# Layer 1's weighted sum in whole fp32, two 64-column tiles of the array at a time

## The chip, the cores and the metric

The kernel runs on one core of a Trainium2 chip. The metric is the device time of one execution in microseconds (us), median of several runs.

A core has a matrix engine (TensorE; PE in the profile, its weight loads PEld), a vector engine (VectorE, DVE), an activation engine (ScalarE, ACT), a general engine (GpSimd, POOL) and a queue that issues DMAs (SyncE, SP). Each runs its own list of instructions in order, and they wait for each other by semaphores.

## The reference

Two layers of attention over an image of 128 channels and 64 x 64 = 4,096 positions, for a batch of 4. Layer 0 is a group norm and a softmax attention with a residual, and its output is layer 1's input. Layer 1, cut to what matters:

```python
xf = x.reshape(b, c, n)                                  # 128 x 4096
theta = einsum('oc,bcn->bon', theta_w, xf) + theta_b     # 64 x 4096
phi   = einsum('oc,bcn->bon', phi_w, xf) + phi_b         # 64 x 4096
g     = einsum('oc,bcn->bon', g_w, xf) + g_b             # 64 x 4096
scores = einsum('bci,bcj->bij', theta, phi)              # 4096 x 4096
attention = softmax(scores, axis=-1)
out = einsum('bci,bij->bcj', g, attention)               # 64 x 4096
out = einsum('oc,bcn->bon', W_w, out) + W_b
return x + out.reshape(b, c, h, w)
```

The change is in the line `out = einsum('bci,bij->bcj', g, attention)`, the weighted sum: for each column j it sums over all rows i. Note that the softmax runs along j, and the sum over i, so the softmax's factor of row i can be put on g's column i instead of on the probabilities.

## The kernel before

**Groups, quarters, tiles.** The 4 batches run one after the other. In each, layer 0 goes through 8 groups of 512 positions, then layer 1 through 8 groups of 512 rows i. A group of layer 1 has 4 quarters q of 1,024 columns j, and a quarter 4 tiles t of 128 rows: 16 score tiles of 128 x 1,024.

**The loop of layer 1** (`iteration_1` of each engine, 7 times a batch with sums, after one run without). It is a pipeline of two groups: while the scores of the next group are made, the probabilities of the group before are summed. PE makes a score tile by 4 fp32r matmuls (L683) into one of two score slots of PSUM, DVE takes its maximum (L1134), ACT writes the exponential into `work`, here `f[:, q, t, :]` (L881), and gives the slot free. Two more uses of the slots in each iteration are the next theta (PE L722, ACT L977, DVE L1080) and the next rows of g (PE L730, DVE L1257). At the end of a group a short chain over ACT, POOL and DVE makes the weights of the 512 rows (L992, L1550, L1272 to L1282).

**The weighted sum** (`sum_tile`). Its result, 128 rows by 1,024 columns of a quarter, is gathered in one of two PSUM pairs of banks (`pair[q % 2]`), and DVE adds it to `acc` (L1230, `add_sum`). The result has 64 rows of its own; the 128 rows of the pair hold two halves, and the last projection's weights stand twice (`wout`), so that it adds the halves up. There are two kinds of tile, by `KIND`:

- whole (the first two of each quarter, W): the stationary matrix is g times the weights in fp32, 64 columns, with 64 columns of zeros beside it; the moving one is the probabilities in fp32. Two matmuls of 512 columns (L760).
- split (the other two, P): g times the weights is taken apart by POOL into a high part rounded to fp32r and a low rest (L1512, L475, L1519), which stand side by side as 128 columns; ACT rounds the probabilities to a high part (L965, `hi_1`) and POOL takes the low rest (L1526, `lo`). Four fp32r matmuls (L769): both parts of the probabilities, two column halves each.

A tile of `work` is overwritten by the next group's exponential only after its sum (whole) or its low rest (split).

**What sets the order.** Each engine's order within a quarter is written out by hand, letter by letter. PE: S a score tile, P a tile of the sum, T theta, G g rows. ACT: E an exponential, H a high part, T theta, D the factors of the rows' weights. DVE: M a maximum, A the addition to `acc`, T and G as before, B the statistics of x, D, R, W the weights of the rows. POOL: G the weighting of g, L a low rest, R and T.

```python
PE_ORDER = ('SSPPSSPP', 'TPSSPPSSP', 'PSSPPSSP', 'PGSSPSSPP')
```

**The turn** between two batches (`turn`) has an order of its own on each engine (`PE_TURN` and so on). It mixes the sums of the last group (P, A), the output projection (O: PE L785, DVE L1330, then SP's store), the group norm's statistics of the next batch (M, E on PE, T, N on DVE), the folding of its gain into three weight matrices (F: DVE L1354 to L1356), and the projections and first scores of layer 0 (K, Q, V, S). The next x is loaded by SP after the last group's first quarter is summed (`end_of_batch`). The first turn has no sums, the last one only sums, additions and output projections.

Of the kernel before, what the change touches and what calls it, by code (L numbers as in the profile page):

```python
# [17 lines left out]
F32 = mybir.dt.float32  # L18
# [5 lines left out]
P = 128  # L24
B = 4
# [67 lines left out]
KIND = ('WWPP', 'WWPP', 'WWPP', 'WWPP')  # L93
HALVES = (slice(0, 2), slice(2, 4))
HL_RING = 4
FLAT = "".join(KIND)
IS_SPLIT = [k != "W" for k in FLAT]
N_SPLIT = sum(IS_SPLIT)
N_WHOLE = NQ * NT - N_SPLIT
N_BY = {k: FLAT.count(k) for k in "PD"}  # L100
assert N_SPLIT % HL_RING == 0


def split_at(n):

    turn, at = divmod(n, NQ * NT)
    return turn * N_SPLIT + sum(IS_SPLIT[:at])


def whole_at(n):  # L110

    turn, at = divmod(n, NQ * NT)
    return turn * N_WHOLE + at - sum(IS_SPLIT[:at])


def low_at(n):

    turn, at = divmod(n, NQ * NT)
    return turn * N_BY[FLAT[at]] + FLAT[:at].count(FLAT[at])


def is_split(n):

    return IS_SPLIT[n % (NQ * NT)]


def kind_at(n):

    return FLAT[n % (NQ * NT)]


FIRST_SPLIT = [k.count("W") for k in KIND]
MOST_SPLIT = NT - min(FIRST_SPLIT)
assert all(k[:w] == "W" * w and "W" not in k[w:] for k, w in zip(KIND, FIRST_SPLIT))

PE_ORDER = ('SSPPSSPP', 'TPSSPPSSP', 'PSSPPSSP', 'PGSSPSSPP')
# [5 lines left out]
ACT_ORDER = ('E0 E1 H6 E2 H7 E3'.split(),  # L144
             'T0 H6 E0 E1 E2 E3 H7'.split(),
             'H6 E0 E1 E2 E3 H7'.split(),
             'E0 E1 D0 E2 E3 D1 H6 H7'.split())
# [8 lines left out]
             'A2 G0 M0 M1 D0 M2 M3 R0 W0 D1 A3 R1 W1'.split())  # L156
# [56 lines left out]
def phi_use(c):  # L213
# [3 lines left out]

DONE_H = sum(q * NT + int(k[1:]) >= NQ * NT for q in range(NQ) for k in ACT_ORDER[q] if k[0] == "H")
DONE_L = {e: sum(q * NT + int(k[1:]) >= NQ * NT for q in range(NQ) for k in o[q] if k[0] == "L")
          for e, o in (("D", DVE_ORDER), ("P", POOL_ORDER))}  # L220
assert ACT_TURN.count("H") == N_SPLIT - DONE_H and POOL_TURN.count("L") == N_BY["P"] - DONE_L["P"]
SPLIT_TILES = [n for n in range(NQ * NT) if IS_SPLIT[n]]
POOL_TILES = [n for n in range(NQ * NT) if FLAT[n] == "P"]


# [15 lines left out]
def build(nc, x, out, w):  # L241
    with ExitStack() as ctx:
# [23 lines left out]
        spare = o + 2 * N  # L266
        assert spare + max(0, 2 * HL_RING - 2 * NQ) * QW <= 4 * L + 2 * N + RING * 4 * N
        homes = [2 * L + i * QW for i in range(2 * NQ)] + [spare + i * QW for i in range(2 * HL_RING - 2 * NQ)]
        homes = [r[:, a:a + QW] for a in homes]
        hlh, hll = [homes[2 * i] for i in range(HL_RING)], [homes[2 * i + 1] for i in range(HL_RING)]  # L270
        ghl = [r[:, o + i * N:o + (i + 1) * N].rearrange("p (t c) -> p t c", t=NT) for i in range(2)]
# [14 lines left out]
        gwh = [sb(f"g_whole{i}", [P, max(FIRST_SPLIT), P]) for i in range(2)]  # L286
# [74 lines left out]
        s_max1, s_hi1 = sem("max1"), sem("p1_hi")  # L361
        s_lo1 = {"D": sem("p1_lo_vector"), "P": sem("p1_lo_gpsimd")}
# [3 lines left out]
        s_gw, s_gt, s_gh, s_g = sem("g_whole_ready"), sem("g_weighted"), sem("g_hi"), sem("g_ready")  # L366
        s_masks, s_pick = sem("masks_ready"), sem("picks_ready")
        s_pvs = [sem(f"pv1_split{i}") for i in range(HL_RING)]
        s_pvf = sem("pv1_whole")
# [121 lines left out]
        def _(sp):  # L491
            for s in (*s_free, *s_oev, *s_pvs, *s_acc, s_h1, s_h2):
# [3 lines left out]
            sp.sem_inc(s_pv, PV_CREDIT)  # L496

# [80 lines left out]
        def _(pe):  # L578
# [125 lines left out]
            def iteration_1(b, g, has_pv):  # L704
# [29 lines left out]
                for q in range(1 if first_run else 0, NQ):  # L734
# [16 lines left out]
            def sum_tile(b, g, n):  # L751
                gi = Groups(pe, b, g, NG)
                q, t = n // NT, n % NT
                a = pair[q % 2]
                if t == 0:
                    pe.wait_ge(s_acc[q % 2], gi(2, CREDIT + q // 2))
                if not is_split(n):
                    pe.wait_ge(s_gw, gi(NQ, q + 1))
                    for c in range(2):
                        ins = mm(a[:, c * N:(c + 1) * N], gwh[q % 2][:, t, :],  # L760
                                 f[:, q, t, c * N:(c + 1) * N], start=(t == 0), stop=False)
                    ins.then_inc(s_pvf, 1)
                else:
                    m = split_at(n)
                    pe.wait_ge(s_g, gi(NQ, q + 1))
                    pe.wait_ge(s_lo1[kind_at(n)], gi(N_BY[kind_at(n)], low_at(n) + 1))
                    for part in (hlh, hll):
                        for c in range(2):
                            ins = mm(a[:, c * N:(c + 1) * N], ghl[q % 2][:, t, :],  # L769
                                     part[m % HL_RING][:, c * N:(c + 1) * N],  # L770
                                     start=False, stop=(t == NT - 1 and part is hll))
                    ins.then_inc(s_pvs[m % HL_RING], 1)

            def turn(b, first, more=True):
# [33 lines left out]
                for what in PE_TURN:  # L808
# [21 lines left out]
                    elif kind == "P" and not first:  # L830
                        if pvs % NT == 0 and pvs >= 2 * NT:
                            pe.wait_ge(s_ofr, last * NQ + OUT_CREDIT + pvs // NT - 1)
                        sum_tile(last, NG - 1, pvs)
# [31 lines left out]
        def _(act):  # L865
# [90 lines left out]
            def hi_1(b, g, n, first_run):  # L956

                gi = Groups(act, b, g, NG)
                q, t = n // NT, n % NT
                if q == NQ:  # L960
                    home = score_home(Uses(act, b, g, PER_G1), b, t, first_run)
                    act.wait_ge(home.s_free, home.given_up)
# [4 lines left out]
            def iteration_1(b, g, has_pv):  # L967
# [11 lines left out]
                def exp1(n):  # L979
# [5 lines left out]
                    elif has_pv:  # L985
                        act.wait_ge(s_lo1[kind_at(n)], gi(N_BY[kind_at(n)], low_at(n) + 1))
# [651 lines left out]
```

## Time and profile before

| | |
|---|---|
| time, median of 3 runs | 3189.78 us (3185.34 to 3190.25) |
| the profiled execution's own time | 3190.14 us |
| its span in the profile | 3188.2 us |
| busy: PE, DVE, ACT, POOL | 93%, 73%, 67%, 72% |
| mean granted clock of TensorE | 0.986 |

The profile is of one execution. Busy time is the union of an engine's instructions; the engine's idle time in a row is that just before the instruction, with what ended it behind an arrow. Matmuls are pipelined, and the ends of their rows are modelled, so that they overlap: the distance of starts tells more than the durations. "L760" is line 760 of the kernel. A whole-fp32 matmul appears as two records of weight load and matmul. DMA issues stand as SPq.

### The profile page before, as it was taken

How to read it: one execution, taken by the hardware profiler on the slowest of the kernel's cores; microseconds unless marked ns; L12 is line 12 of the kernel's file. 1: busy time of each engine (PE TensorE's matmuls, PEld its weight loads, DVE VectorE, ACT ScalarE, POOL GpSimd, SP SyncE). 2: the span in 40 equal slices, each digit the busy share in tenths (PEclk: the TensorE clock that was granted, in tenths of full speed). 3: DMA queues.
4: the chain of work that ended last, by engine and by line, in shares of the span. 5: the costliest groups of instructions: out<-in, count | busy, mean ns of one | idle time of the engine just before them, and what ended most of it. 6: DMA issues, size and time to landing. Idle time of an engine off the chain costs nothing.

```text
span 3188.2 us, 40022 instructions
## 1 busy us (share of the span) xinstructions
PE 2957.9 (93%) x11316; PEld 2066.3 (65%) x11316; DVE 2326.3 (73%) x2654; ACT 2149.6 (67%) x3269; POOL 2308.2 (72%) x1617
## 2 busy tenths in 40 slices
PE   6999998999899998999989999899988999989998
PEld 4777765665677776566567777566656777756664
DVE  5888876667688886666678888666667888866664
ACT  3777776776477776777557777677755777767774
POOL 1888886667388888666638988766663888876666
PEclk9999999999999999999999999999999999999999
DMA  4677750001477774000057777400015677730000
GB/s 112 159 165 171 165 131 17 13 13 37 119 167 167 169 169 112 14 13 13 33 138 166 171 164 171 94 13 13 13 53 138 159 167 170 165 85 13 13 14 32
DMA packets 313892, 311.83 MB, mean 98 GB/s; under 512 B 36706, under 2 KB 299490, under 8 KB 313826
## 3 DMA queue, kind: packets, MB, share of 16 engines
q1 hardware_dynamic: 312576, 310.78, 40.7%
q8 instruction: 33, 0.54, 0.1%
q10 hardware_dynamic: 1250, 0.23, 0.0%
q14 instruction: 33, 0.27, 0.0%
HBM read 25.66 MB, written 8.39 MB: 11 GB/s over the span
## 4 chain that ended last, share of the span: by engine, by line
PE 37%; POOL 28%; issue 15%; DVE 7%; SPq 6%; ACT 4%; DMA 2%; POOLq 0%; ACTq 0%; DVEq 0%
POOL operands_r L1452 20%; PE score_slot L683 11%; PE bank_pair L760 10%; SPq L534 6%; PE bank_pair L769 6%; POOL operands_r L1526 3%; ACT work L881 2%; PE score_slot L598 2%; DVE st L1134 2%; POOL work L1469 2%; DVE work L1128 2%; PE bank_pair L621 1%; PE score_slot L798 1%; POOL x_stage L1472 1%; POOL x_residual L1477 1%
## 5 line engine op out<-in xcount | busy, mean ns | idle before, releaser
L598 PE MATMUL score_slot<-operands_r 128*128 128x512 f32 x3072 | 796.7, 400 | 53.4 <-ACT work L870 44.2
L1452 POOL TENSOR_TENSOR operands_r<-acc,operands_r 128x1024 fp32r<-128x1024 f32 x256 | 608.6, 2396 | 295.2 <-ACT operands_r L893 294.6
L881 ACT ACTIVATE work<-score_slot,st 128x1024 f32<-128x1024 f32 x496 | 552.7, 1114 | 385.9 <-DVE st L1134 325.6
L1134 DVE TENSOR_REDUCE st<-score_slot 128x1 f32<-128x1024 f32 x496 | 590.2, 1221 | 302.5 <-PE score_slot L683 299.5
L1171 DVE TENSOR_REDUCE st<-score_slot 128x1 f32<-128x1024 f32 x496 | 596.5, 1210 | 212.9 <-PE score_slot L598 208.0
L1526 POOL TENSOR_TENSOR operands_r<-work,operands_r 128x1024 fp32r<-128x1024 f32 x256 | 602.7, 2377 | 202.0 <-ACT operands_r L965 202.0
L598 PEld LDWEIGHTS score_slot<-operands_r 128*128 128x128 f32 x3072 | 567.6, 190 | 233.9 <-ACT work L870 84.6
L870 ACT ACTIVATE work<-score_slot,st 128x1024 f32<-128x1024 f32 x512 | 567.6, 1109 | 203.0 <-DVE st L1171 145.2
L1452 POOL TENSOR_TENSOR operands_r<-work,operands_r 128x1024 fp32r<-128x1024 f32 x256 | 607.4, 2395 | 104.0 <-ACT operands_r L893 104.0
L1128 DVE STREAM_TRANSPOSE work<-work 128x1024 f32<-128x1024 f32 x512 | 619.8, 1228 | 15.4 <-ACT work L870 6.7
L683 PE MATMUL score_slot<-operands_r 128*128 128x512 f32 x1984 | 563.1, 419 | 35.8 <-ACT work L881 15.1
L683 PEld LDWEIGHTS score_slot<-operands_r 128*128 128x128 f32 x1984 | 364.4, 190 | 207.4 <-issue 72.7
L760 PE MATMUL bank_pair<-work,g_whole 128*128 128x512 f32 x1024 | 478.5, 596 | 19.3 <-POOL g_whole L1500 19.3
L621 PE MATMUL bank_pair<-operands_r 128*128 128x512 f32 x1024 | 428.1, 418 | 45.9 <-POOL operands_r L1452 45.9
L623 PE MATMUL bank_pair<-operands_r 128*128 128x512 f32 x1024 | 401.8, 392 | 0.0
L622 PE MATMUL bank_pair<-operands_r 128*128 128x512 f32 x1024 | 401.6, 392 | 0.0
L893 ACT ACTIVATE operands_r<-work 128x1024 fp32r<-128x1024 f32 x256 | 264.9, 1055 | 159.4 <-DMA work<-work 88.6
L893 ACT ACTIVATE operands_r<-acc 128x1024 fp32r<-128x1024 f32 x256 | 266.4, 1053 | 94.3 <-DMA acc<-work 92.0
L760 PEld LDWEIGHTS bank_pair<-work,g_whole 128*128 128x128 f32 x1024 | 191.1, 189 | 204.0 <-issue 189.2
L769 PE MATMUL bank_pair<-operands_r 128*128 128x512 f32 x1024 | 297.7, 423 | 3.5 <-POOL operands_r L1526 3.5
L965 ACT ACTIVATE operands_r<-work 128x1024 fp32r<-128x1024 f32 x256 | 261.4, 1048 | 26.9 <-PE bank_pair L769 26.9
L621 PEld LDWEIGHTS bank_pair<-operands_r 128*128 128x128 f32 x1024 | 193.2, 189 | 130.2 <-POOL operands_r L1452 49.9
(158 smaller groups left out, 2655.3 us busy)
## 6 DMA issues: line engine op xcount, KB each, us to landing
acc<-work SPq DMA_DIRECT2D x1024, 128.0 KB, 2.3
work<-work SPq DMA_DIRECT2D x1024, 128.0 KB, 2.4
work<-in_x SPq DMA_DIRECT2D x16, 512.0 KB, 5.6
x_residual<-in_x SPq DMA_DIRECT2D x16, 512.0 KB, 4.8
x_stage<-in_x SPq DMA_DIRECT2D x32, 256.0 KB, 2.8
x_stage<-x_residual SPq DMA_DIRECT2D x32, 256.0 KB, 2.3
out<-x_residual SPq DMA_DIRECT2D x16, 512.0 KB, 2.8
wk_sb<-wk_t ACTq DMA_DIRECT2D x1, 64.0 KB
```

Of the source, the lines that this page charges most:

```text
L598: ins = mm(s[:, c * N:(c + 1) * N], a[:, t * P:(t + 1) * P], kk[:, q * QW + c * N:q * QW + (c + 1) * N], start=first, stop=last)
L621: mm(ob, vh[:, c], pth[i][:, rows], start=(m == 0 and h == 0), stop=False)
L683: ins = mm(home.bank[:, c * N:(c + 1) * N], th[:, t * P:(t + 1) * P], ph[:, q * QW + c * N:q * QW + (c + 1) * N], start=first, stop=not first)
L760: ins = mm(a[:, c * N:(c + 1) * N], gwh[q % 2][:, t, :], f[:, q, t, c * N:(c + 1) * N], start=(t == 0), stop=False)
L870: act.activation(dst, home.bank[:, :], ACT.Exp, bias=nm, accum_out=z).then_inc(home.s_free, 1)
L881: act.activation(f[:, q, t, :], home.bank[:, :], ACT.Exp, bias=nm1[:, q, t:t + 1], accum_out=z1[:, q, t:t + 1]).then_inc(home.s_free, 1)
L893: act.activation(in_blocks(pth[i]), swapped_pair(n), ACT.Copy).then_inc(s_hid, 1)
L1128: dve.transpose(tile, tile).then_inc(s_tr, 1)
L1134: dve.tensor_reduce(nm1[:, q, t:t + 1], home.bank[:, :], AXX, ALU.max, negate=True).then_inc(s_max1, 1)
L1171: dve.tensor_reduce(dst, slot[u % 2][:, :], AXX, ALU.max, negate=True).then_inc(s_max, 1)
L1452: pool.tensor_tensor(in_blocks(ptl[i]), swapped_pair(n), in_blocks(pth[i].bitcast(F32)), ALU.subtract).then_inc(s_lod, 1)
L1526: pool.tensor_tensor(hll[m % HL_RING], f[:, q % NQ, t, :], hlh[m % HL_RING].bitcast(F32), ALU.subtract).then_inc(s_lo1["P"], 1)
```

## The change

- All 16 tiles of a group become whole. The high and low parts go, with ACT's `hi_1`, POOL's `lo` and `g_split`, their buffers and their letters H and L.
- `sum_tile` becomes `sum_pair`: two tiles of a quarter at once, the first into rows 0 to 63 of the pair of banks, the second into rows 64 to 127, each with a stationary matrix of 64 columns and no zeros. So the two halves that the projection adds up are now two sets of rows.
- The letter P stands for such a pair, two in a quarter, and G on POOL weights g for one pair.
- One semaphore (`s_pv1`) counts the pairs; an exponential waits for its pair, the addition for the quarter's second pair, and POOL's weighting for the pair that last used the buffer (two buffers of 4 tiles).
- The orders are written anew. On DVE, D1 moves ahead of W0; on POOL, T0 ahead of R0; in the turns the sums, the projections and the additions are ordered anew.

```diff
-PE_ORDER = ('SSPPSSPP', 'TPSSPPSSP', 'PSSPPSSP', 'PGSSPSSPP')
+PE_ORDER = ('SSPPSS', 'PTSSPSS', 'PSSPSS', 'PGSSPSS')
...
-ACT_ORDER = ('E0 E1 H6 E2 H7 E3'.split(),
-             'T0 H6 E0 E1 E2 E3 H7'.split(),
-             'H6 E0 E1 E2 E3 H7'.split(),
-             'E0 E1 D0 E2 E3 D1 H6 H7'.split())
+ACT_ORDER = ('E0 E1 E2 E3'.split(),
+             'T0 E0 E1 E2 E3'.split(),
+             'E0 E1 E2 E3'.split(),
+             'E0 E1 D0 E2 E3 D1'.split())
...
-             'A2 G0 M0 M1 D0 M2 M3 R0 W0 D1 A3 R1 W1'.split())
+             'A2 G0 M0 M1 D0 M2 M3 R0 D1 W0 A3 R1 W1'.split())
...
-POOL_ORDER = ('G0 L2 L3'.split(),
-             'G0 L2 L3'.split(),
-             'L2 G0 L3'.split(),
-             'L2 G0 L3 R0 T0 R1'.split())
+POOL_ORDER = ('G0 G1'.split(),
+             'G0 G1'.split(),
+             'G0 G1'.split(),
+             'G0 G1 T0 R0 R1'.split())
...
-PE_TURN = "P M P E P P P P O0 P F K0 P G O1 Q P P K1 K2 P P S0 K3 O2 P P P P S1 V0 O3 V1 S2 S3 V2 V3".split()
-ACT_TURN = "H H H R H H K0 Q K1 K2 H E0 K3 E1 V0 E2 V1 E3 V2 V3".split()
-DVE_TURN = "C T A0 N F B A1 G O0 K0 O1 Q K1 K2 A2 M0 O2 K3 A3 M1 R0 O3 V0 M2 R1 M3 R2 V1 V2 R3 V3".split()
-POOL_TURN = "G0 L L G1 L L L L L G2 G3 L".split()
+PE_TURN = "P M P E P F P O0 G K0 O1 K1 Q P K2 P S0 O2 K3 S1 P P V0 O3 S2 V1 S3 V2 V3".split()
+ACT_TURN = "R K0 K1 Q K2 E0 K3 E1 V0 V1 E2 E3 V2 V3".split()
+DVE_TURN = "C T N F B A0 G A1 K0 O0 K1 Q A2 K2 M0 O1 R0 K3 M1 A3 R1 O2 O3 V0 M2 V1 M3 R2 V2 R3 V3".split()
+POOL_TURN = "G0 G1 G2 G3 G4 G5 G6 G7".split()
...
-        gwh = [sb(f"g_whole{i}", [P, max(FIRST_SPLIT), P]) for i in range(2)]
+        gwh = [sb(f"g_whole{i}", [P, NT, CI]) for i in range(2)]
...
-            def sum_tile(b, g, n):
+            def sum_pair(b, g, j):
                 gi = Groups(pe, b, g, NG)
-                q, t = n // NT, n % NT
+                q, h = j // 2, j % 2
                 a = pair[q % 2]
-                if t == 0:
+                if h == 0:
                     pe.wait_ge(s_acc[q % 2], gi(2, CREDIT + q // 2))
...
+                pe.wait_ge(s_gw, gi(PV_PAIRS, j + 1))
+                for c in range(2):
+                    for u in range(2):
+                        ins = mm(a[u * CI:(u + 1) * CI, c * N:(c + 1) * N], gwh[q % 2][:, 2 * h + u, :],
+                                 f[:, q, 2 * h + u, c * N:(c + 1) * N], start=(h == 0), stop=(h == 1))
+                ins.then_inc(s_pv1, 1)
...
-            def g_and_low(b, g):
+            def weighted(b, g, j):
...
+                q, h = j // 2, j % 2
+                c = HALVES[h]
+                if q == 0:
+                    pool.wait_ge(s_w1[h], gi(1, 1))
+                pool.wait_ge(s_pv1, gi(PV_PAIRS, j + 1))
+                pool.tensor_tensor(gwh[q % 2][:, c, :], gsb[:, :].rearrange("p (t c) -> p t c", t=NT)[:, c, :],
+                                   wgt1[:, q, c].unsqueeze(2).broadcast_to([P, 2, CI]),
+                                   ALU.mult).then_inc(s_gw, 1)
```

## Rows read from the trace of the kernel before

**Rows 1.** The page: span, and busy time, share and instructions of each engine.
```profile
span 3188.2 us, 40022 instructions
...
PE 2957.9 (93%) x11316; PEld 2066.3 (65%) x11316; DVE 2326.3 (73%) x2654; ACT 2149.6 (67%) x3269; POOL 2308.2 (72%) x1617
```

**Rows 2.** Timeline of PE in layer 1: start us, us, engine, line, operation, count.
```profile
550.56 1.02 PE L722 MATMUL score_slot<-x_residual,wth_sb 128*128 x2
...
590.07 1.02 PE L722 MATMUL score_slot<-x_residual,wth_sb 128*128 x2
```

**Rows 3.** One such iteration: us, each engine's busy us (count), clock, DMA share, GB/s.
```profile
550.56:590.07 39.51, 38.71 (x140) 24.97 (x139) 27.06 (x33) 27.93 (x46) 27.48 (x31) 1.00 0.04 13
```

**Rows 4.** Timeline of PE, the same iteration, columns as in group 2.
```profile
551.42 1.88 PE L760 MATMUL bank_pair<-work,g_whole 128*128 128x512 f32 x4
...
571.04 1.00 PE L730 MATMUL score_slot<-wg_sb,x_stage 128*128 128x64 f32 x8
571.85 2.11 PE L683 MATMUL score_slot<-operands_r 128*128 128x512 f32 x8
...
578.00 1.98 PE L769 MATMUL bank_pair<-operands_r 128*128 128x512 f32 x8
```

**Rows 5.** Lines L760, L769: ns min/median/max of one, first and last start, forms.
```profile
L760 PE MATMUL bank_pair<-work,g_whole x1024: 590/592/1061, 503.1 to 3178.0; 128*128 128x512 f32 x171
...
L769 PE MATMUL bank_pair<-operands_r x1024: 387/389/1415, 509.2 to 3180.1; 128*128 128x512 f32 x171
```

**Rows 6.** Timeline of PE in layer 0, around a matmul on 64 rows.
```profile
217.50 1.52 PE L598 MATMUL score_slot<-operands_r 128*128 128x512 f32 x6
218.95 0.72 PE L639 MATMUL bank_pair<-weights_spread,pick_quarter 64*128 64x512 f32 x2
...
219.94 0.40 PE L622 MATMUL bank_pair<-operands_r 128*128 128x512 f32 x1
```

**Rows 7.** Lines of POOL and ACT, one iteration: count, busy us, mean ns, idle.
```profile
L1526 POOL TENSOR_TENSOR operands_r<-work,operands_r 128x1024 fp32r<-128x1024 f32 x8 | 18.9, 2376 | 6.0 <-ACT operands_r L965 6.0
...
L965 ACT ACTIVATE operands_r<-work 128x1024 fp32r<-128x1024 f32 x8 | 8.2, 1048 | 0.0
```

**Rows 8.** Timeline of ACT, PE and DVE around the score slots.
```profile
585.89 1.12 ACT L881 ACTIVATE work<-score_slot,st 128x1024 f32<-128x1024 f32 x1 [0.51 <-PE bank_pair L760]
...
587.25 1.16 PE L683 MATMUL score_slot<-operands_r 128*128 128x512 f32 x4 [0.46 <-ACT work L881]
...
588.44 1.23 DVE L1134 TENSOR_REDUCE st<-score_slot 128x1 f32<-128x1024 f32 x1 [0.39 <-PE score_slot L683]
...
591.22 0.68 ACT L977 ACTIVATE operands_r<-score_slot,fold 128x512 fp32r<-128x512 f32 x1
...
591.94 0.76 DVE L1080 SCALAR_TENSOR_TENSOR operands_r<-score_slot,fold,operands_r 64x512 fp32r<-64x512 f32 x1 [0.29 <-ACT operands_r L977]
```

**Rows 9.** The first turn with sums, columns as in group 3.
```profile
775.50:841.70 66.20, 56.79 (x211) 34.89 (x209) 42.29 (x52) 26.66 (x35) 26.62 (x28) 0.95 0.28 96
```

**Rows 10.** The same turn's timeline; last a line's durations as in group 5.
```profile
786.09 1.16 PE L769 MATMUL bank_pair<-operands_r 128*128 128x512 f32 x4 [0.99 <-POOL operands_r L1526]
...
787.28 1.29 SPq L500 DMA_DIRECT2D work<-in_x  x3
...
797.10 0.59 PE L821 MATMUL score_slot<-gn,wke_sb 128*128 128x1 f32 x2 [3.78 <-DVE wve_sb L1356]
...
L1354 DVE TENSOR_SCALAR wke_sb<-wk_sb,gn x4: 288/2336/2348, 21.3 to 2367.1; 128x128 f32<-128x128 f32 x4
```

**Rows 11.** Timeline of POOL, PE and DVE in the last turn.
```profile
3154.25 11.64 POOL L1526 TENSOR_TENSOR operands_r<-work,operands_r 128x1024 fp32r<-128x1024 f32 x5
...
3146.23 3.67 PE L760 MATMUL bank_pair<-work,g_whole 128*128 128x512 f32 x8 [2.31 <-POOL g_whole L1500]
...
3183.80 1.28 DVE L1330 SCALAR_TENSOR_TENSOR x_residual<-bank_pair,fold,x_residual 128x1024 f32<-128x1024 f32 x1 [2.08 <-PE bank_pair L785]
```

**Rows 12.** Timeline of PE's weight loads in layer 1.
```profile
538.25 1.79 PEld L769 LDWEIGHTS bank_pair<-operands_r 128*128 128x128 f32 x8
```

More of the change, by code:

```diff
@@ L88 @@
                 "D0 D1 D2 D3 Y1 Y2 Y3".split())
-KIND = ('WWPP', 'WWPP', 'WWPP', 'WWPP')
 HALVES = (slice(0, 2), slice(2, 4))
[L95 to L134, printed above, removed]
-PE_ORDER = ('SSPPSSPP', 'TPSSPPSSP', 'PSSPPSSP', 'PGSSPSSPP')
-ACT_ORDER = ('E0 E1 H6 E2 H7 E3'.split(),
-             'T0 H6 E0 E1 E2 E3 H7'.split(),
-             'H6 E0 E1 E2 E3 H7'.split(),
-             'E0 E1 D0 E2 E3 D1 H6 H7'.split())
+PV_PAIRS = NQ * 2
+PV1_CREDIT = PV_PAIRS // 2
+PE_ORDER = ('SSPPSS', 'PTSSPSS', 'PSSPSS', 'PGSSPSS')
[3 more added lines that the diff above has]
+             'E0 E1 D0 E2 E3 D1'.split())
 DVE_ORDER = ('M0 M1 M2 M3'.split(),
@@ L215, in phi_use @@
     return {0: U_PHI0, NQ - 1: U_BEGIN + BEGIN.index("phi")}.get(c, U_PHI1 + c - 1)
[L218 to L223, printed above, removed]
 U_TH, U_G = NT, (NQ - 1) * NT + 1
@@ L265, in build @@
         phh, phl = kh, kl
[L266 to L271, printed above, removed]
         f = sb("work", [P, NQ, NT, QW])
@@ L365, in build @@
             for n in ("nmin1", "efac1", "ez1", "zsum1", "zrec1", "wgt1")]
-        s_gw, s_gt, s_gh, s_g = sem("g_whole_ready"), sem("g_weighted"), sem("g_hi"), sem("g_ready")
+        s_gw = sem("g_weighted")
         s_masks, s_pick = sem("masks_ready"), sem("picks_ready")
-        s_pvs = [sem(f"pv1_split{i}") for i in range(HL_RING)]
-        s_pvf = sem("pv1_whole")
+        s_pv1 = sem("pv1_pair")
         s_acc = [sem(f"acc_added{i}") for i in range(2)]
@@ L491, in _ @@
         def _(sp):
-            for s in (*s_free, *s_oev, *s_pvs, *s_acc, s_h1, s_h2):
+            for s in (*s_free, *s_oev, *s_acc, s_h1, s_h2):
                 sp.sem_inc(s, CREDIT)
@@ L830, in turn @@
                     elif kind == "P" and not first:
-                        if pvs % NT == 0 and pvs >= 2 * NT:
-                            pe.wait_ge(s_ofr, last * NQ + OUT_CREDIT + pvs // NT - 1)
-                        sum_tile(last, NG - 1, pvs)
+                        if pvs % 2 == 0 and pvs >= 4:
+                            pe.wait_ge(s_ofr, last * NQ + OUT_CREDIT + pvs // 2 - 1)
+                        sum_pair(last, NG - 1, pvs)
                         pvs += 1
@@ L982, in exp1 @@
                     act.wait_ge(s_max1, gi(NQ * NT, NQ * NT + n + 1))
[L983 to L986 removed]
+                    if has_pv:
+                        act.wait_ge(s_pv1, gi(PV_PAIRS, PV1_CREDIT + n // 2 + 1))
                     exp_1(score_home(uses, b, n, first_run), n)
@@ L1030, in turn @@
                         continue
-                    if kind == "H" and not first:
-                        hi_1(last, NG - 1, his[0], False)
-                        his = his[1:]
-                    elif kind == "R":
+                    if kind == "R":
                         act.wait_ge(s_gm2, b + 1)
@@ L1562, in iteration_1 @@
                     for what in POOL_ORDER[q]:
-                        kind, i = what[0], q * NT + int(what[1])
+                        kind = what[0]
                         if kind == "G" and has_pv:
-                            weighted(q)
-                        if kind == "L" and (has_pv or i >= NQ * NT):
-                            lo(i)
+                            weighted(b, g, 2 * q + int(what[1]))
                         if kind == "T":
```

106 lines of the change are left out of this document (10 added, 96 removed).

## The prediction

> **What bounds the kernel now.** I read first the page's busy line [rows 1]: PE is busy 93% of the span, DVE, ACT and POOL about 70% each. The change touches layer 1 alone, so next came one steady iteration of it. Theta's matmul (L722) starts every 39.5 us [rows 2]; 7 such iterations a batch make 28, or 1,106 us of 3,188. In one, PE is busy 38.7 us, DVE 27.1, ACT 27.9, POOL 27.5, the clock granted in full [rows 3]: PE bounds it.
>
> PE's ends are modelled, so I count starts. Eight L769 matmuls (fp32r) last 1.98 us from the first start to the last end, one lasts 0.389: 1.59 / 7 = 0.227 us each. A whole-fp32 matmul is recorded as two instructions; four records of L760 last 1.88 us, one 0.592: 1.29 / 3 = 0.429 us a record, 0.858 a matmul [rows 4, 5]. So an iteration holds 64 score matmuls x 0.227 = 14.5 us, theta 0.86, g rows (L730, 571.04 to 571.85) 0.81, 8 whole tiles x 4 records x 0.429 = 13.7, 8 split tiles x 4 x 0.227 = 7.3: 37.2 us, and 2.3 us in which PE waits.
>
> **The change part by part.**
>
> *PE's work.* The 8 split tiles go (-7.3 us), and all 16 become whole: 16 x 4 = 64 records of 0.429 us, 27.5 us if they run one behind the other, against 21.0 for the sum now. What it gains hangs on two matmuls, in columns 0 to 63 and 64 to 127, running at once. No row of before shows it: its matmuls follow each other at 0.227 us or more [rows 4 to 6]. The bounds are 64 record times (nothing overlaps) and 32 (all does). I take a value between from the order of issue. Each matmul is two records on the same columns: u0 high, u0 low, u1 high, u1 low. If starts stay in order, as every row has them, u0 low waits for u0 high, u1 high starts with u0 low, u1 low with the next u0 high. A pair of tiles (8 records) takes 5 record times, not 4: 2.15 us; two adjacent pairs (in q = 0) 9. Per iteration 6 x 5 + 9 = 39 record times, 16.7 us.
>
> The Trainium skill (TensorE: Matmul & The Clock Gate, Part 3: Packing small matmuls) has three column tiles of 32 at 2.38 times one; at the same yield per tile two would give 1.59, an estimate, and the pair 2.16 us. No run here shows it; the sum would be the same.
>
> *Changing the array's shape.* The nearest row is L639, a matmul on 64 rows between others on 128. From the last L598 start before it (217.50 + 1.52 - 0.39 = 218.63) to the second start behind it (219.94) are 1.31 us for four matmuls that take 0.91 in a row: 0.40 us for going in and coming back [rows 6]. Half rows are not half columns; between 0 and 0.40 I take 0.40, since it is the only change of shape in the trace. The sum has 7 separate blocks an iteration: 2.8 us.
>
> *Waits of PE.* POOL's eight subtractions (18.9 us), its rounding and splitting of g, and ACT's eight roundings (8.2) go [rows 7]. ACT falls from 28 to 20 us, POOL from 27 to under 9, DVE keeps 27: none can bound a period of 36 to 39. The loop through the two score slots remains. From a waiting start of PE (587.25) to the maximum 1.19, maximum 1.23, then exp 1.12 and 0.24 to PE's next start: 3.8 us per use of a slot [rows 8]. Two score tiles and a pair need 1.82 + 2.15 + 0.40 = 4.4 us, so within a quarter the loop hides. It shows twice. At the iteration's end the order is now SS|SS, where eight L769 matmuls (1.8 us, at 578.00) lay between [rows 4]: 3.8 less the two tiles' 1.8 leaves 1.9 us. Behind theta the slot is held 0.86 + 0.3 to ACT's L977, 0.68, 0.76 on DVE and 0.2 to PE, 2.8 us [rows 8], while PE has theta, one score tile and 0.2 for the shape, 2.0: 0.8 us. Two restarts at 0.2 more: 3.1 us. New too: exp(0) waits for a whole pair where it waited for one tile; the second pair behind it covers that, and would cost under 1 us uncovered.
>
> *Iteration:* 14.5 + 0.86 + 0.81 + 16.7 + 2.8 + 3.1 = 38.8 against 39.5: -0.7 us, x 28 = -20 us.
>
> *The three turns between batches* last 66 us each, PE busy 57 [rows 9]. The sum there falls from 21.0 to 16.7 + 2.8, -1.5 us. DVE's folds of the gain (L1354 and two like it) take 2.34 us each beside POOL's streaming and 0.29 in the first turn, where there is no sum; PE waits 3.8 us for the last of them and 1.0 for a low part of POOL's [rows 10]. Those waits go: -5. Next late is PE itself with projections and layer 0's scores. -6.5 each, -20 us; bounds -2 (the sum's part and little else) and -13 (all of the turn's 9.4 us of idle, and the 3.3 that a granted clock of 0.95 takes [rows 9]). SP's load of x waits for the last group's first two pairs and is issued some 4 us earlier than now (787.28) [rows 10]; behind it on SP are the stores, which come later anyway.
>
> *The last turn* is a chain of POOL and PE: POOL's five subtractions in one piece alone last 11.6 us [rows 11]. Laid out anew with the same durations: first pair at 3146.2 as the first tile now, since both wait for POOL's weighting [rows 11]; four pairs in one block of 17 record times to 3153.7; two projections to 3157.4, addition 0 by then; two pairs, 4.1, to 3161.5; their sum 3162.9, the addition that frees the other pair of banks 3164.2; two pairs to 3168.8; sum 3170.2, projection 3172.2, addition 3173.8, and 3.1 for the store as now (the last addition ends at 3183.80 + 1.28 [rows 11], the span at 3188.2 [rows 1]): 3176.9 against 3188.2, -11 us.
>
> *Sum:* -20 - 20 - 11 = -51 on 3190.1 us (the profiled execution's own time, 1.9 above its span; the runs' median is 3189.8, so nothing is added): **3139 us**.
>
> **The rivals.**
>
> *Both streams fully at once* (32 record times, 13.7 us an iteration), if each column tile takes its next record from a queue of its own. Iteration 32.7 + 3.2 = 35.9 to 36.3; the slot loop (3.8 against 3.9 per two tiles) stops more. -3.3 x 28 = -92, turns -24, last -13: 3060 us. If the change of shape is free as well, 35.1 an iteration and 3030; free with 39 record times, 36.0 and 3060. Against: records start in order in every row; for: nothing in the trace forbids it.
>
> *The change doesn't do what it says, and slower:* the two columns of tiles run in turn, 64 record times: 14.5 + 1.7 + 27.5 + 2.8 + 3.1 = 49.6, +10.1 x 28 = +283; turns +4 each, last 0: 3485 us. For: no two matmuls overlap anywhere before, and half the array (L639) costs a matmul no less than the whole [rows 6]. Against: nothing but the different columns. It decides early: the change breaks even at about 43 record times, so at least a third of the 64 must be hidden.
>
> *Weight loads that can't hide.* Now loads lie under matmuls (eight loads of L769 take 1.79 us, the matmuls' own spacing [rows 12]). Were a load in one column tile to wait for the other tile's matmul, each record time would grow by up to 0.11, the gap between L639's two starts (0.72 - 0.39 = 0.33) and 0.227 [rows 6]: 39 x 0.11 = +4.2 an iteration, half that if 64 columns load in half the time. +1.4 to +3.5 x 28 = +39 to +98, the turns and the last one together -25 to -16: 3205 to 3270 us. The Trainium skill (the same page and section) says that loads overlap running matmuls only in another row group, and both tiles have all rows; by that rule this rival would hold. In the full array the trace disagrees, so I leave it a small chance.
>
> **How the numbers follow.** Forecast (in-order overlap) 0.50, its own range 3100 to 3175; full overlap or a free change of shape 0.20; in turn 0.17; uncovered loads 0.07; rest near no change 0.06. A measurement here tells 0.2% (6 us) from no change. Faster: 0.50 + 0.20 = 0.70; same 0.06; slower 0.17 + 0.07 = 0.24. The range leaves out the serial case and the upper half of the uncovered loads (0.2): 3030 to 3235.
>
> **What would show it.** Starts of the new matmuls: two within some 10 ns, then 0.43, five steps a pair (mine); pairs of starts at once, four steps (full); eight even steps (in turn); steps of 0.5 (loads). The first score matmuls behind a block: 0.2 late or not. Theta to theta 38.8, 36 or 49.6 us. PE waiting 1.9 us at the start of each iteration for exp of tile 14. The folds at 0.3 us in every turn. I am wrong if the clock falls in the new waits (now granted in full there [rows 3]), or if the turns' chain keeps its length.

## The result and the profile after

| | median us | range | runs |
|---|---|---|---|
| before | 3187.6 | 3185.0 to 3190.3 | 4 |
| after | 3060.6 | 3059.9 to 3065.2 | 4 |

Ratio 0.9609, 95% interval 0.9593 to 0.9624: 127 us faster, where 51 were forecast (3139 us). The time is that of the rival in which both streams overlap in full.

The page of after, the same lines as [rows 1]: POOL fell from 72% to 52% of the span, ACT from 67% to 62%; PE is at 92%, was 93%, of a shorter span.

```profile
span 3058.0 us, 38819 instructions
PE 2803.7 (92%) x11316; PEld 1789.8 (59%) x11316; DVE 2291.9 (75%) x2654; ACT 1895.3 (62%) x3013; POOL 1601.5 (52%) x1105
```

Two iterations, columns as in [rows 3]. The first takes 36.4 us at the full clock. The second has the same work and takes 37.7 at a granted clock of 0.95. Of the 24 intervals between thetas inside the loops, 17 are of the first kind (36.33 to 36.39), 7 of the second (37.72 to 37.75).

```profile
547.74:584.12 36.38, 34.05 (x140) 16.25 (x139) 26.84 (x34) 19.96 (x38) 5.33 (x14) 1.00 0.04 14
584.12:621.87 37.75, 35.52 (x141) 16.75 (x139) 26.84 (x34) 19.93 (x38) 5.33 (x14) 0.95 0.04 14
```

The timeline of PE in the first of them. Eight records of L705 last 1.94 us, where four of L760 lasted 1.88 [rows 4]; sixteen, which are two adjacent pairs, last 3.65. PE waits in two places of size: at 550.52 behind theta, at 574.13 for exp of tile 14.

```profile
548.74 1.20 PE L628 MATMUL score_slot<-operands_r 128*128 128x512 f32 x4
550.52 1.21 PE L628 MATMUL score_slot<-operands_r 128*128 128x512 f32 x4 [0.58 <-DVE operands_r L992]
551.66 1.94 PE L705 MATMUL bank_pair<-work,g_whole 128*64 128x512 f32 x8
...
570.29 2.22 PE L628 MATMUL score_slot<-operands_r 128*128 128x512 f32 x8
574.13 2.35 PE L628 MATMUL score_slot<-operands_r 128*128 128x512 f32 x8 [1.63 <-ACT work L816]
576.61 3.65 PE L705 MATMUL bank_pair<-work,g_whole 128*64 128x512 f32 x16
580.19 2.13 PE L628 MATMUL score_slot<-operands_r 128*128 128x512 f32 x8
```

The timeline again, in a window that holds only the first instants of one such block. Two records of 0.643 us each fit into 0.65: they start 7 ns apart.

```profile
563.51 0.65 PE L705 MATMUL bank_pair<-work,g_whole 128*64 128x512 f32 x2
```

### The profile page after: what moved, and what is told of

Read it like the earlier page. It is cut to its first block, busy times and chain, and to the rows that moved or that the text cites. A ratio compares the mean times of both kernels' runs of the same rounds, so it can differ in the third digit from the quotient of the medians.

```text
span 3058.0 us, 38819 instructions
## 1 busy us (share of the span) xinstructions
PE 2803.7 (92%) x11316; PEld 1789.8 (59%) x11316; DVE 2291.9 (75%) x2654; ACT 1895.3 (62%) x3013; POOL 1601.5 (52%) x1105
## 4 chain that ended last, share of the span: by engine, by line
PE 41%; POOL 25%; issue 15%; SPq 6%; DVE 6%; ACT 5%; DMA 2%; POOLq 0%; ACTq 0%; DVEq 0%
POOL operands_r L1354 20%; PE bank_pair L705 16%; PE score_slot L628 13%; SPq L479 6%; PE score_slot L543 3%; POOL work L1371 2%; DVE st L1046 2%; ACT work L816 1%; DVE operands_r L992 1%; DVE work L1040 1%; DMA acc<-work 1%; PE bank_pair L566 1%; PE bank_pair L568 1%; PE score_slot L667 1%; PE bank_pair L567 1%
## 5 line engine op out<-in xcount | busy, mean ns | idle before, releaser
L543 PEld LDWEIGHTS score_slot<-operands_r 128*128 128x128 f32 x3072 | 566.2, 189 | 236.3 <-ACT work L805 84.9
L1354 POOL TENSOR_TENSOR operands_r<-work,operands_r 128x1024 fp32r<-128x1024 f32 x256 | 608.2, 2398 | 94.6 <-ACT operands_r L828 94.5
L628 PEld LDWEIGHTS score_slot<-operands_r 128*128 128x128 f32 x1984 | 350.3, 192 | 326.8 <-ACT work L816 208.7
L705 PE MATMUL bank_pair<-work,g_whole 128*64 128x512 f32 x2048 | 503.3, 619 | 22.6 <-POOL g_whole L1399 20.4
L566 PE MATMUL bank_pair<-operands_r 128*128 128x512 f32 x1024 | 427.8, 418 | 47.6 <-POOL operands_r L1354 47.2
L568 PE MATMUL bank_pair<-operands_r 128*128 128x512 f32 x1024 | 401.8, 392 | 0.0
L567 PE MATMUL bank_pair<-operands_r 128*128 128x512 f32 x1024 | 401.3, 392 | 0.0
L828 ACT ACTIVATE operands_r<-work 128x1024 fp32r<-128x1024 f32 x256 | 264.9, 1055 | 148.7 <-DMA work<-work 77.6
L420 POOL TENSOR_TENSOR operands_r<-operands_r,zeros 128x128 fp32r<-128x128 f32 x128 | 58.6, 458 | 515.3 <-PE score_slot L628 508.8
L705 PEld LDWEIGHTS bank_pair<-work,g_whole 128*64 128x64 f32 x2048 | 131.4, 140 | 281.3 <-issue 251.7
L1399 POOL TENSOR_TENSOR g_whole<-setup_only,st 128x128 f32<-128x128 f32 x256 | 100.0, 401 | 364.1 <-PE bank_pair L705 346.6
L566 PEld LDWEIGHTS bank_pair<-operands_r 128*128 128x128 f32 x1024 | 192.9, 188 | 132.0 <-POOL operands_r L1354 47.9
L567 PEld LDWEIGHTS bank_pair<-operands_r 128*128 128x128 f32 x1024 | 193.5, 189 | 45.2 <-issue 9.6
```

Source lines behind the costliest of these rows:

```text
L543: ins = mm(s[:, c * N:(c + 1) * N], a[:, t * P:(t + 1) * P], kk[:, q * QW + c * N:q * QW + (c + 1) * N], start=first, stop=last)
L566: mm(ob, vh[:, c], pth[i][:, rows], start=(m == 0 and h == 0), stop=False)
L567: mm(ob, vl[:, c], pth[i][:, rows], start=False, stop=False)
L628: ins = mm(home.bank[:, c * N:(c + 1) * N], th[:, t * P:(t + 1) * P], ph[:, q * QW + c * N:q * QW + (c + 1) * N], start=first, stop=not first)
L705: ins = mm(a[u * CI:(u + 1) * CI, c * N:(c + 1) * N], gwh[q % 2][:, 2 * h + u, :], f[:, q, 2 * h + u, c * N:(c + 1) * N], start=(h == 0), ...
L828: act.activation(in_blocks(pth[i]), swapped_pair(n), ACT.Copy).then_inc(s_hid, 1)
```

## The experiments

The code that most of them edit is the body of `sum_pair` (h, u and c as in the change).

**Order of issue (e1).** The step of the forecast most in doubt was that starts stay in the order of issue. The next kernel makes that order as bad as it can be within a pair.

```diff
-                for c in range(2):
-                    for u in range(2):
+                for u in range(2):
+                    for c in range(2):
```

> The changed kernel with one edit: in a pair's four matmuls the two loops are exchanged, so that both column halves of u=0 are issued before those of u=1 (u0c0 u0c1 u1c0 u1c1 where it was u0c0 u1c0 u0c1 u1c1). Theory A, each column tile takes its next record when it is free, whatever the order of issue: four steps of 0.43 us a pair as in the changed kernel, iterations of 36.4 us, about 3061 us in all. Rival B, records start in the order of issue and one that must wait holds up all behind it: u0c1 waits for u0c0, so a pair takes 7 steps and two adjacent pairs 13, 55 record times an iteration for 32; +23 x 0.429 = +9.9 us, iterations of 46.3 us, +276 us over 28 and some 30 in the turns, about 3370 us. Between the two: a look ahead of a few records only, 5 or 6 steps a pair, 3130 to 3300 us.

Measured: 3054.3 us, ratio to before 0.9588 (0.9566 to 0.9610), the same as after within the intervals (3 of its 24 iterations are long ones for 7 in after, at 1.4 us each). On the timeline of PE eight records still last 1.94 us; in the second row, a window of a few ns at the block's start, the first two records fit into 0.66 us, 13 ns apart.

```profile
543.66 1.94 PE L705 MATMUL bank_pair<-work,g_whole 128*64 128x512 f32 x8
...
543.66 0.66 PE L705 MATMUL bank_pair<-work,g_whole 128*64 128x512 f32 x2
```

Rival B falls. The trace does not name a record's columns, but records on one column tile run one at a time, 0.43 us apart (e2, below), so two that start together belong to two tiles. The four records for columns 0 to 63 that are issued first take four steps by themselves, and all eight are done in four: the other tile's first starts ahead of three that were issued before it. The Trainium skill (TensorE: Matmul & The Clock Gate, Part 3: Packing small matmuls) says that matmuls start and end in program order, without reordering; this trace disagrees on the starts.

**How far ahead (e9).** In the first quarter two pairs are adjacent. Issued as one, they put eight records for one tile ahead of the other tile's first.

```diff
-                for c in range(2):
-                    for u in range(2):
...
+                many = (0, 1) if q == 0 else (h,)
+                for u in range(2):
+                    for k in many:
+                        for c in range(2):
```

> The changed kernel with the two adjacent pairs of each iteration's first quarter issued as one: first all four matmuls of u=0 (eight records for the first column tile), then all four of u=1; likewise the first two pairs of a turn. Theory A, a column tile's records wait in a queue of their own that holds at least eight: the second tile starts some 26 ns behind the first (3.3 ns a record, as 7 ns behind two records and 13 behind four), the block takes 8 steps of 0.43 as now, 3061 us within 5. Rival B, the look ahead ends somewhere between four and eight records: the second tile starts one or more steps late and the block ends as much later, 0.43 to 1.7 us an iteration, +12 to +48 us, 3073 to 3110 us. Rival C, no look ahead, but order of issue was never strict between neighbours only: the second tile starts 3.4 us late, 28 x 3 = +84 us or more.

Measured: 3188.5 us, ratio 1.0004 (0.9992 to 1.0016). The timeline of PE; the first three rows are windows that end early, the last two the whole block and what comes behind it.

```profile
2993.08 0.64 PE L709 MATMUL bank_pair<-work,g_whole 128*64 128x512 f32 x1 [0.86 <-POOL g_whole L1403]
...
2993.08 2.36 PE L709 MATMUL bank_pair<-work,g_whole 128*64 128x512 f32 x5 [0.86 <-POOL g_whole L1403]
...
2994.42 1.08 PE L709 MATMUL bank_pair<-work,g_whole 128*64 128x512 f32 x3
...
2993.08 5.42 PE L709 MATMUL bank_pair<-work,g_whole 128*64 128x512 f32 x16 [0.86 <-POOL g_whole L1403]
2999.80 2.35 PE L628 MATMUL score_slot<-operands_r 128*128 128x512 f32 x8 [1.30 <-ACT work L820]
```

One record takes 0.64 us by itself, the first five 2.36: four steps of 0.43 and the 0.64 of the last, so they run one at a time. The third row begins at 2994.42 with the fourth; the fifth starts at 2994.85, and so does the second tile's first. The whole block lasts 5.42 us where after's has 3.65: 1.77 us, 4.1 record times more. The weight loads show it too (timeline of PE's loads): one a step until 2994.85, then three together.

```profile
2993.56 0.14 PEld L709 LDWEIGHTS bank_pair<-work,g_whole 128*64 128x64 f32 x1 [0.29 <-issue]
2993.99 0.14 PEld L709 LDWEIGHTS bank_pair<-work,g_whole 128*64 128x64 f32 x1 [0.29 <-issue]
2994.42 0.14 PEld L709 LDWEIGHTS bank_pair<-work,g_whole 128*64 128x64 f32 x1 [0.29 <-issue]
2994.85 0.20 PEld L709 LDWEIGHTS bank_pair<-work,g_whole 128*64 128x64 f32 x3 [0.29 <-issue]
```

So the second tile starts only with the first tile's fifth record, when that one runs and three more wait behind it. One running and three waiting is also what stood ahead in the kernel with the loops exchanged, and there nothing was held up. The mechanism is rival B's, its size the upper end (1.7 us). The time is above B's range (3073 to 3110), since the merged block costs more than I had counted: PE waits 0.86 us for the second pair's weighting ahead of it, and exp(0) now waits for both pairs, 1.30 us behind it. 1.77 + 0.86 + 1.30 = 3.9 of the 4.1 us that an iteration grew (36.4 to 40.45).

**One column tile (e2), and the whole array (e3).** In the first kernel both matmuls of a pair go to columns 0 to 63; in the second the weights are 128 columns wide, the upper half zeros.

```diff
-                        ins = mm(a[u * CI:(u + 1) * CI, ...], ..., start=(h == 0), stop=(h == 1))
+                        ins = mm(a[0:CI, ...], ..., start=(h + u == 0), stop=(h + u == 2))
```

> The changed kernel with both matmuls of a pair in the same column tile (columns 0 to 63), summed there one behind the other; the addition takes the 64 rows that are used. Theory A, the gain is two column tiles at once, and 64 columns alone are no faster than 128: 64 record times an iteration for 32, +32 x 0.429 = +13.7 us, iterations of 50.1 us, +384 us over 28, and +8 to +13 us in each of four turns: 3475 to 3500 us. Rival B, a matmul on 64 columns is faster by itself: records under 0.43 us, down to 0.21, where the time would stay near 3061 us.

> The changed kernel with all 16 tiles as whole fp32 on the full array: weights of 128 columns, the upper 64 of them zeros, one behind the other (some small buffers moved to make room for the zeros). Against one column tile alone this leaves out the seven changes of the array's shape an iteration. Theory A, in and out cost 0.34 us a block as read from the starts: 7 x 0.34 = 2.4 us less an iteration than with one column tile, 47.7 us, 3400 to 3435 us in all. Rival B, the shape costs nothing and the 0.34 us is something else around a block (the semaphore, the wait for weights): the same time as with one column tile, within 10 us.

Measured: 3503.8 us, ratio 1.0999 (1.0974 to 1.1024), and 3420.1 us, ratio 1.0736 (1.0712 to 1.0761). On one tile, the timeline of a pair on PE, then windows of two iterations (columns as in [rows 3]), a long one and a clean one:

```profile
545.73 3.65 PE L705 MATMUL bank_pair<-work,g_whole 128*64 128x512 f32 x8
```

```profile
569.67:620.90 51.23, 48.79 (x139) 21.12 (x138) 26.79 (x33) 19.93 (x37) 5.31 (x14) 0.97 0.03 10
3168.08:3217.90 49.82, 47.25 (x140) 20.70 (x139) 26.79 (x33) 19.92 (x37) 5.31 (x14) 1.00 0.03 11
```

On the whole array, the same two views:

```profile
540.15 3.59 PE L705 MATMUL bank_pair<-work,g_whole 128*128 128x512 f32 x8
```

```profile
514.48:562.05 47.57, 44.97 (x140) 25.13 (x138) 26.83 (x33) 19.92 (x37) 5.08 (x14) 1.00 0.03 11
```

Eight records on one column tile last 3.65 us, as sixteen do on two: 64 columns alone are no faster, the gain is the overlap. Rival B of the first falls. The clean iterations take 49.8 and 47.6 us; 2.25 over seven blocks is 0.32 us for a change of shape, in and out, so rival B of the second falls too. (Starts in after's trace give 0.34: 0.09 on the way in, 0.05 at the first step, 0.20 over two score matmuls behind the block.) One tile came out 4 us above what A gave; the clock was lower in 16 of its 24 iterations (51.2 us). On the whole array it was lower in 7 of 24 (48.8 us).

**The clock (e6, beside e5).** In after, the longer iterations lose their 1.4 us at one place. Windows of a clean iteration's wait and what follows, then of a long one's:

```profile
570.29:574.13 3.84, 2.22 (x10) 1.34 (x8) 2.59 (x5) 2.60 (x7) 1.08 (x3) 1.00 0.00 0
574.13:576.61 2.48, 2.36 (x9) 1.35 (x9) 2.10 (x8) 1.43 (x4) 0.61 (x2) 1.00 0.00 0
606.64:610.49 3.85, 2.21 (x11) 1.35 (x9) 2.60 (x5) 2.60 (x7) 1.08 (x3) 1.00 0.00 0
610.49:613.45 2.96, 2.96 (x9) 1.64 (x9) 2.55 (x9) 1.42 (x4) 0.81 (x3) 0.74 0.00 0
613.45:617.94 4.49, 4.49 (x18) 1.27 (x17) 2.02 (x2) 1.59 (x3) 1.32 (x4) 0.79 0.19 58
```

Both waits are alike (3.84 and 3.85 us for eight score matmuls that take 1.8). Behind the second the clock is granted at 0.74 and 0.79 over 7.5 us (the mean of stretches at 2.4 and at 1.2 GHz), and in full again from 617.94 on. The next kernel puts work of no use into the wait.

```diff
+                        if what == "X" and has_pv:
+                            pe.wait_ge(s_acc[0], gi(2, CREDIT + 2))
+                            for i in range(6):
+                                mm(pair[0][:, 0:N], phh[:, 0:P], phh[:, 0:N], start=True, stop=True)
```

> The changed kernel with six matmuls of no use (128x512, fp32r, into the pair of banks that is free there) behind the last score matmul of each iteration, in the wait of about 1.8 us for the exp of tile 14. Theory A, TensorE's idle time there lets the granted clock fall in some iterations: with 1.4 us of work in it the clock stays full, all iterations take 36.4 us and the time is some 11 us less, 3050 us. Rival B, the clock falls for another reason (two column tiles at once, say): 37.7 us as often as before, 3061 us. Rival C, the filler holds up the score matmuls behind it: 36.6 us each and over 3061.

The unchanged kernel ran beside it:

> The changed kernel itself, once more, so that the runs beside it on the same chip can be told from it by less than half a per cent. 3061 us within 3; iterations of 36.4 us, and about 7 in 24 of 37.7 us where the granted clock falls at the wait between two iterations.

Measured: 3047.5 us, ratio 0.9574 (0.9561 to 0.9587), against 3058.8 and 0.9595 (0.9580 to 0.9609). The timeline of PE around the filler (L692), and the window of an iteration that was a long one in after:

```profile
609.18 1.52 PE L692 MATMUL bank_pair<-operands_r 128*128 128x512 f32 x6
610.97 2.36 PE L628 MATMUL score_slot<-operands_r 128*128 128x512 f32 x8 [0.27 <-ACT work L820]
```

```profile
584.60:620.96 36.36, 35.39 (x146) 17.36 (x145) 26.84 (x34) 19.98 (x38) 5.31 (x14) 1.00 0.04 14
```

All 24 iterations take 36.36 to 36.40 us; in the unchanged kernel 8 of 24 took 37.7. The wait that is left on PE's timeline is 0.27 us. Theory A holds, and the gain is what it gave, 11 us: the work in the wait costs nothing, the wait without it costs more than its length. Single runs of the two kernels overlap (3045.1 to 3053.8 us against 3049.2 to 3061.5), so the size rests on the trace as much as on the medians: 8 x 1.4 = 11 us. Rival B falls a second time by the kernel on the whole array, which has no column tiles and 7 long iterations of 24. How many are long differs from profile to profile of the same loop: 3, 3, 7, 8 and 8 of 24 (e1, e7, after, e4, e5).

**The turn (e4, e7).** Measured from the first sum matmul of the last group to the next batch's first block swap; first the rows of before, then of after.

```profile
779.47 0.67 PE L760 MATMUL bank_pair<-work,g_whole 128*128 128x512 f32 x1 [2.02 <-POOL g_whole L1500]
...
842.88 7.20 SPq L534 DMA_DIRECT2D acc<-work  x11
```

```profile
761.03 0.65 PE L705 MATMUL bank_pair<-work,g_whole 128*64 128x512 f32 x2 [3.99 <-POOL g_whole L1399]
...
767.78 0.29 DVE L1256 TENSOR_SCALAR wke_sb<-wk_sb,gn 128x128 f32<-128x128 f32 x1
...
768.85 0.27 PE L756 MATMUL score_slot<-gn,wke_sb 128*128 128x1 f32 x1
...
811.20 4.28 SPq L479 DMA_DIRECT2D acc<-work  x6
```

63.4 us became 50.2, and over the three turns 63.5 became 50.9, -12.6. The folds (L1256 to L1258) take 0.29 us where they took 2.34 [rows 10]; the products behind them start 7.8 us after the first sum matmul, not 17.6. Two kernels undo a part each. The first puts three subtractions of POOL where the folds run:

```diff
+                    for i in range(RING):
+                        pool.tensor_tensor(ptl[i], ptl[i].bitcast(F32), pth[i].bitcast(F32), ALU.subtract)
```

> The changed kernel with three POOL subtractions of 128x1024 (as layer 0's, on a ring that is not in use there) put between its weightings in each of the three turns between batches, where DVE's folds of the gain run; no result of theirs is used. Theory A, the folds took 2.34 us before because POOL streamed beside them: two or three folds go from 0.29 to about 2.3 us and PE's products behind them come 4 to 6 us later; +9 to +18 us in all, 3070 to 3079 us. Rival B, the folds were slow for another reason: they stay at 0.29 us and the time at 3061 us. Or A holds for the folds but the turn has cover elsewhere: folds slow, time within 3 us.

Measured: 3071.6 us, ratio 0.9634 (0.9610 to 0.9657). The timeline of DVE in the first turn, then of POOL:

```profile
765.89 2.06 DVE L1225 SCALAR_TENSOR_TENSOR gn<-gn,mv 128x1 f32<-128x1 f32 x1
768.90 0.17 DVE L1250 RECIPROCAL gn<-gn 128x1 f32<-128x1 f32 x1 [0.94 <-ACT gn L948]
768.98 0.14 DVE L1251 COPY gn<-score_slot 128x1 f32<-128x1 f32 x1
769.10 1.17 DVE L1253 TENSOR_TENSOR gn<-gn,vec 128x1 f32<-128x1 f32 x1
770.30 2.33 DVE L1256 TENSOR_SCALAR wke_sb<-wk_sb,gn 128x128 f32<-128x128 f32 x1
772.55 0.43 DVE L1257 TENSOR_SCALAR wqe_sb<-wqs_sb,gn 128x128 f32<-128x128 f32 x1
...
765.59 6.96 POOL L1443 TENSOR_TENSOR operands_r<-operands_r 128x1024 fp32r<-128x1024 f32 x3
```

POOL's three operations take 6.96 us, 2.32 each, so they end near 767.9, 770.2 and 772.55. Three operations of DVE run long, and each ends within 0.1 us of one of these: 765.89 + 2.06, 769.10 + 1.17, 770.30 + 2.33. A reciprocal and a copy between them keep their 0.17 and 0.14, and the fold at 772.55 takes 0.43 once POOL's last is over. So DVE is not slowed, it waits for the end of POOL's instruction, in some forms of operation only. The Trainium skill (SBUF — State Buffer, SBUF: two separate sides) says that the two engines share a pair of ports, which one of them holds for a whole instruction; on DVE's side that concerns operations with two inputs in SBUF or in a fast mode. The trace agrees on the hold and on the two operations with two inputs (L1225, L1253); whether the fold runs in such a mode no row shows. The turn is 55.9 us, 5.0 of the 12.6 back, and the whole run 11.0 us longer than after, 3.7 a turn: some of it is won back behind the turn (from the last theta ahead of a turn to the first behind it, some 470 us, it is 3.9 to 4.5 us). Only one of the three folds is hit, not two or three as I had written; two other small operations of that chain are.

The second takes the old order on three engines:

```diff
-PE_TURN = "P M P E P F P O0 G K0 O1 K1 Q P K2 P S0 O2 K3 S1 P P V0 O3 S2 V1 S3 V2 V3".split()
+PE_TURN = "P M E P P O0 F K0 P G O1 Q P K1 K2 P S0 K3 O2 P P S1 V0 O3 V1 S2 S3 V2 V3".split()
```

> The changed kernel with the order of work of the kernel before in the turn between batches, written for pairs, on TensorE, VectorE and ScalarE. Theory A, the turn became shorter by the sums' overlap and by the folds that no longer wait beside POOL, and the order matters little: 3061 us within 5. Rival B, a part of the 12.5 us that each turn gained is the new order: the folds go back behind the first addition and the first output projection, some 3 us later, so 3 to 5 us in each of three turns, 3070 to 3076 us.

Measured: 3059.4 us, ratio 0.9605 (0.9590 to 0.9619): by the total theory A, but only 3 of its iterations were long ones for 8 in the unchanged kernel, and that hid the turn. By the trace the turns are 52.5, 53.6 and 53.6 us, 2.4 more than after's, the products behind the folds 11.4 to 12.5 us after the first sum matmul. So rival B is right in kind, with 2.4 us where it gave 3 to 5.

The last turn, PE and DVE, as in [rows 11]: from the first sum matmul to the final addition's start 26.2 us, where it was 37.6.

```profile
3027.35 1.08 PE L705 MATMUL bank_pair<-work,g_whole 128*64 128x512 f32 x4 [4.00 <-POOL g_whole L1399]
...
3053.60 1.28 DVE L1232 SCALAR_TENSOR_TENSOR x_residual<-bank_pair,fold,x_residual 128x1024 f32<-128x1024 f32 x1 [0.89 <-PE bank_pair L720]
```

**The waits that are left (e8).** If they are the two score slots' loop, uses of the slots taken away must shorten the iteration.

```diff
-PE_ORDER = ('SSPPSS', 'PTSSPSS', 'PSSPSS', 'PGSSPSS')
+PE_ORDER = ('SSPPSS', 'PSSTPSS', 'PSSPSS', 'PSSPSSG')
...
+                        mm(pair[0][:, 0:N], wth[:, :], xr[:, bass.ds(g * N + 2 * N, N)],
+                           start=True, stop=True).then_inc(s_tp, 1)
```

> The changed kernel with theta's matmul and the g rows taken out of the two score slots: both go into the pair of banks 0 where it is free (theta between the two blocks of the second quarter, the g rows behind the last score matmul, into the wait for the exp of tile 14). Theory A, TensorE's remaining waits are the score slots' loop of 3.8 us: 16 uses of the slots an iteration for 18; the wait behind theta (0.8 us) goes, the g rows' 0.8 to 1.0 us lie in the wait at the end, which shrinks to about 1 us: iterations of 33.3 to 33.8 us, 28 x (-2.6 to -3.1), with the clock's dips gone 2965 to 2990 us. Rival B, another loop takes over (ACT or DVE late by the moved work, the pair of banks not free in time): iterations of 35.5 us or more, 3035 us or more.

Measured: 3003.4 us, ratio 0.9433 (0.9419 to 0.9447), faster than both kernels. The timeline of PE at an iteration's end, and the window of an iteration:

```profile
2897.03 1.00 PE L683 MATMUL bank_pair<-wg_sb,x_stage 128*128 128x64 f32 x8
2898.90 2.35 PE L630 MATMUL score_slot<-operands_r 128*128 128x512 f32 x8 [0.86 <-ACT work L836]
```

```profile
547.67:582.31 34.64, 33.61 (x139) 16.39 (x138) 26.57 (x34) 19.75 (x37) 5.30 (x14) 1.00 0.05 15
```

Theory A in kind: the wait behind theta is gone, the one for exp of tile 14 shrank from 1.63 to 0.86 us with the g rows (L683) in it, no iteration is a long one, and all take 34.6 to 34.7 us. The iteration is 0.9 us longer than the most that A gave, the total 13 us above its range: between two blocks without theta PE now has 3.9 to 4.2 us a step, where two score tiles, a pair and the change of shape take 1.82 + 1.72 + 0.34 = 3.9 and the loop 3.8, so it can gain little more there. What makes up the 0.9 us was not tried. Rival B's 35.5 us isn't reached.

## Why the prediction was wrong

*What failed* is one step, the order of starts: 39 record times for a pair's streams, with u1's first record held behind u0's second. The starts 7 ns apart and e1 show 32. That is 7 x 0.429 = 3.0 us an iteration, 84 us of the 28, and 3 us in each turn. I had weighed "records start in order in every row" as evidence; but in every row of before each matmul used all 128 columns, so that no row could show anything else.

*The iteration* by its terms:

| us | forecast | measured | from |
|---|---|---|---|
| scores, theta, g rows | 16.2 | 16.2 | not changed |
| sum's records | 16.7 | 13.7 | 32 x 0.429, e1 |
| changes of shape | 2.8 | 2.3 to 2.4 | e2 against e3; starts |
| PE waiting | 3.1 | 4.1 | the rest of 36.4 |
| clock | 0 | 0.4 | mean of 24 is 36.8, e6 |
| sum | 38.8 | 36.8 | |

*Shape:* right in kind, 0.40 against 0.32 to 0.34, from half rows to half columns. *Waits:* the places were right. At the end 574.13 - 570.29 less 1.8 for eight score matmuls gives 2.0 (1.9 forecast), behind theta 550.52 - 548.74 less 0.9 gives 0.9 (0.8). What was left out is mostly the second score tile behind the wait, which waits for exp of tile 15: 576.61 - 574.13 less 1.8, 0.7 with the way into the block. So 3.5 of the 4.1 us are found at these three places. *The clock* I had named as what would make me wrong; it fell, and e6 gives it 11 us.

*The turns:* -6.5 forecast, -12.6 measured, at the lower bound (-13). The folds' -5 is of the right size, though not measured by itself: the 5.0 that e4 brings back are from one fold and two small operations, where the kernel before held three folds. The sum's part was -1.5 by 39 record times and is 21.0 - 13.7 - 2.4 = -4.9 by 32; e2's turns (63.6 us, 12.7 over after's) show that the sum's time counts there nearly in full, since its 32 more records take 13.7. The new order, 2.4 us by e7, I had not priced at all. Together -12.3; that these three add is worked out, not tried in one run. *The last turn:* -11 forecast, -11.4 measured (42.0 to 30.6 us from its first sum matmul to the end), nearer than the 13 of full overlap, but by luck. The window of the turn's first block of 32 records:

```profile
3027.35:3036.07 8.72, 8.72 (x33) 3.12 (x33) 1.46 (x3) 0.00 (x0) 2.32 (x6) 0.80 0.00 0
```

Its 16 steps of 0.43 make 6.9 us; it takes 8.7 at a granted clock of 0.80, and without that the turn would be nearer -13. (The forecast's layout also has 4.6 us for its last two pairs, where the two before have 4.1.)

*The sum:* 28 x (39.53 - 36.38) = -88, the clock +11, turns -38, last turn -11: -126 against the measured -127.

*The rivals.* Full overlap gave 3060 us, at 0.20 the second likeliest; its iteration (35.9 to 36.3) nearly holds for the clean ones (36.4), and its turns of -8 were again too small, by e7's order among others. That the total was met to the microsecond is partly luck: the clock's +11 and the turns' -14 lie outside it. The serial rival was priced right in its iteration, as e2 shows: 49.6 us an iteration forecast, 49.8 measured at the full clock, 3485 against 3504 us. The rest of its sum was not: e2's turns came out as long as before's (63.6 against 63.5 us, +4 forecast), and the clock took some 26 us (16 of 24 iterations at 1.4, for 28) that the sum had not. Loads that can't hide: steps of 0.43, not 0.5, so no; the rule of the Trainium skill behind it (TensorE: Matmul & The Clock Gate, Part 3: Packing small matmuls: loads overlap only in another row group) does not hold here, where both tiles use all rows and loads of 133 to 137 ns lie under running matmuls.

## What to carry to other kernels

Two matmuls on 64 columns each, in different column tiles, give all of their overlap, if no more than four records of one tile stand ahead of the other's next (eight did hold it up); so alternate the tiles, and count 0.3 us for each block in another shape. When a term rests on how two things overlap, and no row of the trace has both, take the two ends as the forecast's cases rather than a value between. And a wait on the bounding engine may cost more than its length: 1.4 us of useless matmuls in it gained 11 us here.

## What the runs showed of the hardware

- A column tile takes its records past those of the other tile that were issued earlier and wait: with four ahead the second tile starts 13 ns late, with eight it starts 1.77 us late, together with the fifth of them. Nothing between four and eight was tried.
- 64 columns instead of 128 change nothing in a record's 0.429 us; a block in the other shape costs 0.32 to 0.34 us in and out.
- Three DVE operations that take 0.16 to 0.29 us alone took 1.2 to 2.3 us beside POOL operations of 2.3, each ending with one of them; others passed.
- TensorE's wait of 2.0 us between iterations was followed by a fall of the granted clock (0.74 to 0.79 over some 7 us in the case shown) in 7 of 24 cases in after, 8 in its second profile, 7 on the whole array, 16 with one column tile, and in none with the wait filled. What decides in which iterations it falls stays open.
